# Expert results: written in place and gathered later, or scattered into a table sorted by token

**Trace summary.** One profiled execution on the slowest core, in us unless ns is written; L12 is line 12 of the kernel. 1 busy time (PEld: TensorE's weight loads), 2 busy tenths in 40 slices (PEclk: granted clock), 3 DMA queues, 4 the chain that ended last, 5 costly groups with the idle time before them and its releaser, 6 DMA issues. The chain is left out here.

```text
span 2256.5 us, 41638 instructions
## 1 busy us (share of the span) xinstructions
PE 1785.9 (79%) x12330; PEld 1476.5 (65%) x12330; DVE 1662.7 (74%) x3870; ACT 1137.7 (50%) x2912; POOL 974.2 (43%) x1161
## 2 busy tenths in 40 slices
PE   3999476766988879788587888278888688888999
PEld 1777465654666679688355555178887566657998
DVE  1555799985999868544588888467777599977776
ACT  1333477773666644355355555233333366665555
POOL 0000132322665547300477775467776366642221
PEclk8999689996999989999699999689999899998999
DMA  5000980002000012344200000000000100000000
GB/s 177 1 0 0 335 313 0 0 0 70 1 0 0 0 57 76 104 150 141 74 28 28 27 27 15 19 1 0 0 0 1 38 1 0 0 0 11 19 23 24
DMA packets 90076, 99.42 MB, mean 44 GB/s; under 512 B 6177, under 2 KB 85109, under 8 KB 89973
## 3 DMA queue, kind: packets, MB, share of 16 engines
q1 hardware_dynamic: 83829, 81.38, 10.9%
q0 software_dynamic: 6144, 16.79, 2.3%
HBM read 39.95 MB, written 58.20 MB: 43 GB/s over the span
## 5 line engine op out<-in xcount | busy, mean ns | idle before, releaser
L1379 POOL TENSOR_TENSOR L_prob<-L_raw,L_inv 128x512 f32<-128x512 f32 x192 | 206.2, 1074 | 233.2 <-DVE L_inv L1177 232.6
L1293 ACT ACTIVATE L_pt<-ps 128x512 f32<-128x512 f32 x192 | 114.7, 597 | 150.4 <-PE ps L1014 146.1
L1160 DVE TENSOR_REDUCE L_neg_max<-ps 128x8 f32<-128x616 f32 x192 | 152.4, 794 | 46.7 <-PE ps L998 46.2
L84 PE MATMUL ps<-L3f_xt_hi,L3f_w_hi 128*128 128x256 f32 x512 | 149.4, 292 | 5.5 <-DVE L3f_w_lo L1436 5.5
L2208 ACT ACTIVATE L3f_act<-ps,expert_b 128x256 f32<-128x256 f32 x256 | 107.3, 470 | 91.3 <-PE ps L84 91.3
L1270 ACT ACTIVATE L_raw<-ps,L_neg_max 128x77 f32<-128x77 f32 x384 | 118.6, 337 | 55.6 <-DVE L_neg_max L1160 55.3
L84 PE MATMUL ps<-L3f_xt_lo,L3f_w_hi 128*128 128x256 f32 x512 | 145.5, 284 | 0.0
L84 PE MATMUL ps<-L3f_xt_hi,L3f_w_lo 128*128 128x256 f32 x512 | 145.4, 284 | 0.0
L1390 POOL DMA_INDIRECT w_ffn<-slots,slot_at x64 | 64.3, 1004 | 163.1 <-POOLq L135 152.3
L1014 PE MATMUL ps<-ident,L_prob 128*128 128x128 f32 x768 | 129.0, 292 | 2.5 <-ACT L_pt L1296 2.5
L768 POOL TENSOR_TENSOR L0f_hq<-L0f_h_magic,L0f_magic 128x1024 bf16<-128x1024 f32 x32 | 60.6, 1893 | 143.6 <-ACT L0f_h_magic L715 143.6
(11 more groups left out here) (395 smaller groups left out, 6411.5 us busy)
## 6 DMA issues: line engine op xcount, KB each, us to landing
slots<-zero_rows SPq DMA_DIRECT2D x6, 5760.0 KB, 35.8
w_ffn<-slots SPq DMA_DIRECT2D x39, 256.0 KB, 2.7
slots<-w_ffn SPq DMA_DIRECT2D x39, 256.0 KB, 2.2
x_resid<-in_x SPq DMA_DIRECT2D x1, 4096.0 KB, 17.1
out_x<-x_resid SPq DMA_DIRECT2D x16, 256.0 KB, 2.1
w_ffn<-in_w_t SPq DMA_DIRECT2D x2, 1024.0 KB, 8.9
w_ffn<-in_expert_w SPq DMA_DIRECT2D x2, 1024.0 KB, 6.4
ctx_t<-in_ctx_t SPq DMA_DIRECT2D x1, 1232.0 KB, 5.5
```

The lines of the kernel that those rows point to most:

```text
L84: last = pe.matmul(out, lhs[a], rhs[b], start=start and i == 0, stop=stop and i == 2)
L1160: v.tensor_reduce(nm, sc, X_AXIS, ALU.max, negate=True).then_inc(maxed, 1)
L1293: a.activation(pt[:, m, :, t * P:(t + 1) * P], c.ps[:, PT_BANK + n % 2, :].rearrange("p (i s) -> p i s", i=NP), ACT.Copy).then_inc(pt_done, 1)
L1379: g_.tensor_tensor(prob[:, n, 0:HC * C64].rearrange("p (h s) -> p h s", s=C64), src[:, :, 0:C64], by.broadcast_to([P, HC, C64]), ALU.mult)
```

**Timings so far.**

| what | value |
|---|---|
| time, median of 3 runs | 2257.06 us (2256.56 to 2262.11) |
| profiled execution, its own time | 2258.25 us |
| its span in the trace | 2256.5 us |
| mean granted TensorE clock | 0.922 |
| busy, share of the span | PE 79%, DVE 74%, ACT 50%, POOL 43% |
| routing stage of L1f, 810 to 931 us | DVE busy 99.35 us, POOL 80.94 us |
| expert stage of L1f, 931 to 1076 us | PE 122.89, DVE 59.91, ACT 72.36, POOL 0.00 us |
| L2 attention, 1076 to 1400 us | PE 247.23, DVE 259.38, ACT 158.29, POOL 213.13 us |
| one store of a tile's results (256 KB) | 2.2 us from issue to landing, median |

**Computes.**

```python
x_flat = layernorm(x)                              # 4096 tokens x 256
probs = softmax(x_flat @ router)                   # 8 experts
topk_probs, topk_idx = top_k(probs, 2)
expert_out[e] = (silu(x_flat @ gate[e]) * (x_flat @ up[e])) @ down[e]
x = x + sum_k topk_probs[:, k] * expert_out[topk_idx[:, k]] + shared_experts(x_flat)
x = x + attention_L2(layernorm(x), ctx)
```

**Change tried.** The table's rows get two more elements: twice the token's index, and the row that the token's second choice has. Tokens are scattered with them. In the expert stage VectorE works out from them where each result row belongs (`target`), and GpSimd scatters the result rows by two indirect DMAs per tile into a table sorted by token (`put_rows`); rows of the table that hold no token point past the end and are dropped. The second attention loads each batch's rows by one plain DMA of SyncE (`pick`), those of the first two batches ahead of the weights of the next layer, and GpSimd's steps run as a loop there.

```diff
-        self.slots = nc.dram_tensor("slots", (self.SLOTS, D), F32, kind="Internal").ap()
+        self.slots = nc.dram_tensor("slots", (self.SLOTS, D + 2), F32, kind="Internal").ap()
+        self.results = nc.dram_tensor("results", (2 * B * S, D), F32, kind="Internal").ap()
...
# attention, SyncE
+            def pick(b):
+                if b >= 2:
+                    sp.wait_ge(combined, CH * (b - 1))
+                rows = c.results[b * 2 * S:(b + 1) * 2 * S, :].rearrange("(t p k) d -> p t k d", p=P, k=2)
+                sp.dma_start(c.picked[:, b % 2, :, :].rearrange("p (t k) d -> p t k d", k=2), rows).then_inc(c.picked_in[b % 2], 16)
+
             sp.dma_start(bo_row[:, :], c.io[f"{name}_bias_row"]).then_inc(row_loaded, 16)
+            if combines:
+                pick(0)
+                pick(1)
             prefetch(sp)
+            if combines:
+                for b in range(2, B):
+                    pick(b)
...
# attention, GpSimd
-            def gather(b, i):
...
-                g_.indirect_dma_start(c.picked[:, b % 2, i, :], None, c.slots[:, :], at).then_inc(c.picked_in[b % 2], 16)
...
-            if combines:
-                for i in range(CH):
-                    gather(0, i)
-                for b in range(-LEAD, B + TAIL):
-                    step(b, b % 2)
-            else:
-                batches(g_, step, LEAD, TAIL)
+            batches(g_, step, LEAD, TAIL)
...
# moe_top2, SyncE
-            def store(n):
-                sp.wait_ge(out_done, n + 1)
-                sp.dma_start(rows_of(row[n]), rows_out[:, n % R, :, :]).then_inc(rows_stored[n % R], 16)
...
# moe_top2, VectorE: routing (places), then the expert stage
                 v.tensor_copy(slots[:, b, :], slot[:, :]).then_inc(placed_done, 1)
+                since(v, scattered[b % R], 16 * CH * (b // R))
+                v.tensor_copy(xn[:, b % R, :, D + 1], slot[:, 1:CH:2]).then_inc(placed_done, 1)
...
+            def target(n):
+                v.wait_ge(rows_loaded[n % RI], 16 * (n // RI + 1))
+                since(v, c.put[n % R], 32 * (n // R))
+                v.scalar_tensor_tensor(is_second[:, n % R, :], rows_in[:, n % RI, :, D + 1], row_f[:, n:n + 1], lane[:, :],
+                                       ALU.subtract, ALU.is_equal).then_inc(put_known, 1)
+                v.wait_ge(put_known, 2 * n + 1)
+                v.tensor_tensor(put_at[:, n % R, :], rows_in[:, n % RI, :, D], is_second[:, n % R, :], ALU.add).then_inc(put_known, 1)
+
             for n in range(TILES):
+                target(n)
                 expert_hidden(n)
...
# moe_top2, ScalarE
-                if n >= R:
-                    a.wait_ge(rows_stored[n % R], 16 * (n // R))
+                since(a, c.put[n % R], 32 * (n // R))
...
# moe_top2, GpSimd
             def scatter(b):
+                since(g, scattered[b % R], 16 * CH * (b // R))
+                g.tensor_copy(xn[:, b % R, :, D], ids[:, b * TB:(b + 1) * TB]).then_inc(ids_done, 1)
...
+            def put_rows(n):
+                g.wait_ge(put_known, 2 * (n + 1))
+                g.wait_ge(out_done, n + 1)
+                for t in range(2):
+                    at = bass.IndirectOffsetOnAxis(put_at[:, n % R, t:t + 1], 0)
+                    g.indirect_dma_start(c.results[:, :], at, rows_out[:, n % R, t, :], None, bounds_check=2 * B * S - 1,
+                                         oob_is_err=False).then_inc(c.put[n % R], 16)
...
+            for n in range(TILES):
+                put_rows(n)
+            for i in range(R):
+                g.wait_ge(c.put[i], 32 * len(range(i, TILES, R)))
```

More of the change, by code:

```diff
@@ L115, in __init__ @@
         self.SLOTS, self.CLEARS = 135 * 2 * P, 6
-        self.slots = nc.dram_tensor("slots", (self.SLOTS, D), F32, kind="Internal").ap()
+        self.slots = nc.dram_tensor("slots", (self.SLOTS, D + 2), F32, kind="Internal").ap()
+        self.results = nc.dram_tensor("results", (2 * B * S, D), F32, kind="Internal").ap()
+        self.clear_row = sb("clear_row", [P, D + 2], F32)
+        self.put = [self.sem(f"put{i}") for i in range(3)]
         self.slots_clear = self.sem("slots_clear")
-        self.slot_at, self.coef = sb("slot_at", [P, B, 2 * TB], I32), sb("coef", [P, NT, 2], F32)
+        self.coef = sb("coef", [P, NT, 2], F32)
         self.picked = self.w_ffn[:, 4608:4608 + 2 * 2 * TB * D].rearrange("p (r i d) -> p r i d", r=2, i=2 * TB)
@@ L1187, in combine @@
             def combine(b, p):
-                v.wait_ge(c.picked_in[p], b * 8 * CH + (2 - p) * 8 * CH)
+                v.wait_ge(c.picked_in[p], (b + 2 - p) * 8)
                 for k in range(2):
@@ L1399, in step @@
                     scale(f, q, 0)
-                if combines:
-                    gather(b + 3, 0)
                 if exists(g):
                     diag(g, p)
-                if combines:
-                    gather(b + 3, 1)
                 if exists(f):
                     scale(f, q, 1)
-                if combines:
-                    gather(b + 3, 2)
                 if exists(g):
                     repeat(g, p)
-                if combines:
-                    gather(b + 3, 3)
                 if exists(f):
                     scale(f, q, 2)
-            if combines:
-                for i in range(CH):
-                    gather(0, i)
-                for b in range(-LEAD, B + TAIL):
-                    step(b, b % 2)
-            else:
-                batches(g_, step, LEAD, TAIL)
+            batches(g_, step, LEAD, TAIL)
 def split_weights(v, a, raw, hi, lo, n, pieces, hi_done, split_done, chosen=None):
@@ L1472, in moe_top2 @@
         earlier, every = sb("earlier", [P, P], BF16), sb("every", [P, P], BF16)
-        levels, steps, upper = sb("levels", [1, PER_E]), sb("steps", [1, TILES]), sb("upper", [1, E, E])
+        levels, steps, upper = sb("levels", [P, PER_E]), sb("steps", [P, TILES]), sb("upper", [P, E, E])
         run, bases = sb("run", [P, E]), sb("bases", [P, E])
@@ L1476, in moe_top2 @@
         rstd, shift = sb("rstd", [P, 2, TB]), sb("shift", [P, 2, TB])
-        xn = sb("xn", [P, R, TB, D])
+        xn, ids = sb("xn", [P, R, TB, D + 2]), sb("ids", [P, NT])
         xt = [sb("xt_hi", [P, 2, KC, S], F32R), sb("xt_lo", [P, 2, KC, S], F32R)]
@@ L1484, in moe_top2 @@
         place, placed, slot = sb("place", [P, TB, E]), sb("placed", [P, CH, E]), sb("slot", [P, CH])
-        slots, coef = c.slot_at, c.coef
+        slots, coef = sb("slots", [P, B, CH], I32), c.coef
+        put_at, is_second, lane = sb("put_at", [P, R, 2], I32), sb("is_second", [P, R, 2]), sb("lane", [P, 2])
         gate, hid = sb("gate", [P, 2, S]), sb("hid", [P, 2, S])
         hid_s = [sb("hid_hi", [P, 2, S], F32R), sb("hid_lo", [P, 2, S], F32R)]
[L1488 to L1492, removed]
+        count, filled, tiles_of = sb("count", [P, E]), sb("filled", [P, E, PER_E]), sb("tiles_of", [P, E])
+        summed, ends, gaps = sb("summed", [P, E, E]), sb("ends", [P, E]), sb("gaps", [P, E])
+        past, skipped = sb("past", [P, TILES, E]), sb("skipped", [P, TILES, E])
+        expert_f, row_f = sb("expert_f", [P, TILES]), sb("row_f", [P, TILES])
+        expert_at, row_at = sb("expert_at", [P, TILES], I32), sb("row_at", [P, TILES], I32)
         gate_e, hid_e = sb("gate_e", [P, 2, 2, F]), sb("hid_e", [P, 2, 2, F])
         ht = [sb("ht_hi", [P, 2, ROWS], F32R), sb("ht_lo", [P, 2, ROWS], F32R)]
-        rows_in = c.w_ffn[:, 0:RI * 2 * D].rearrange("p (r t d) -> p r t d", r=RI, t=2)
-        rows_out = c.w_ffn[:, RI * 2 * D:(RI + R) * 2 * D].rearrange("p (r t d) -> p r t d", r=R, t=2)
+        IN = RI * 2 * (D + 2)
+        rows_in = c.w_ffn[:, 0:IN].rearrange("p (r t d) -> p r t d", r=RI, t=2)
+        rows_out = c.w_ffn[:, IN:IN + R * 2 * D].rearrange("p (r t d) -> p r t d", r=R, t=2)
         every_done, one_hot_done = sem("every_done"), sem("one_hot_done")
@@ L1507, in moe_top2 @@
         tabled = sem("tabled")
-        rows_loaded, rows_stored = [sem(f"rows_loaded{i}") for i in range(RI)], [sem(f"rows_stored{i}") for i in range(R)]
+        rows_loaded, put_known, ids_done = [sem(f"rows_loaded{i}") for i in range(RI)], sem("put_known"), sem("ids_done")
         row_turned, row_hi_done, row_lo_done = sem("row_turned"), sem("row_hi_done"), sem("row_lo_done")
@@ L1513, in moe_top2 @@
         RANK = 2 * TB + 5
-        PLACE = 5
-        TABLE = 13
+        PLACE = 6
+        TABLE = 14
         def since(eng, s, n):
@@ L1532, in _ @@
             sp.wait_ge(w_split, len(PIECES))
-            row = {}
             def load(n):
-                row[n] = sp.value_load(row_at[0:1, n:n + 1], min_val=0, max_val=c.SLOTS - ROWS)
+                row = sp.value_load(row_at[0:1, n:n + 1], min_val=0, max_val=c.SLOTS - ROWS)
                 since(sp, row_turned, n - RI + 1)
-                sp.dma_start(rows_in[:, n % RI, :, :], rows_of(row[n])).then_inc(rows_loaded[n % RI], 16)
-            def store(n):
-                sp.wait_ge(out_done, n + 1)
```

(38 more changed lines are left out.)

**Outcome.** Run time went up by 0.58%.

| | median, us | lowest to highest | runs |
|---|---|---|---|
| before | 2257.10 | 2256.56 to 2262.11 | 4 |
| after | 2271.62 | 2269.69 to 2272.99 | 4 |

The ratio is 1.0058, with a 95% interval of 1.0045 to 1.0072: the kernel became slower by some 14 us. The profiled execution after has a span of 2269.0 us at a mean granted clock of 0.918, so the two traces differ by 12.5 us.

A forecast was written before the change was run, and what follows sets the result against it. In the expert stage TensorE, VectorE and ScalarE were taken to pass a tile every 3.48 us, hiding GpSimd's writes. The sum was 2257 + 2 + 1.5 - 5.3 - 2.6, about 2253 us, between 2241 and 2264.

The forecast's parts named there:

- Expert stage, predicted 0 us: Expert stage: GpSimd's 2.7 us of issuing fits into 3.48 per tile, and landing hides in VectorE's 1.41 us idle: 0 us.
- strongest way to the other side: Expert stage: indirect writes land 1.5 us later than the scatters did, some 0.4 us per tile over 39 tiles, 2268 us.
- End of the layer, predicted +1.5 us: Expert layer's end: last writes land some 4 us after their copy, the store took 2.2; coefficients hide part: +1.5 us.
- Routing, predicted +2 us: Routing stage: one more small VectorE copy ahead of a subtraction TensorE awaits 16 times, estimated 0.15 us each: +2 us.
- Second attention, predicted -5.3 and -2.6 us: Second attention: VectorE's waits for gathered data go, -5.3 us at the start; later -3.6, of which perhaps 1 comes back.

**Why the prediction was wrong.**

The forecast was 2253 us, between 2241 and 2264; the kernel took 2271.62. The main cause is that the change keeps GpSimd issuing DMAs to the end of the expert layer. The drain of its DMA queue at the end of the block, which had run under the expert stage, now takes 7.08 us with every engine waiting: the gap between the layers' operations on VectorE went from 0.96 to 9.62 us. With the drain alone left out the gap was 2.45 us. That kernel's time, 2268.84 us, doesn't show it clear of noise, and the expert stage of its profiled execution was 4.9 us longer. With the waits taken out of that stage by five buffers instead of three, the kernel took 2267.41 us, and 2261.01 when the drain was left out too. The second cause is VectorE's wait for landed writes in the expert stage, 3.1 us. What brought the rest isn't explained: in three places TensorE was at 1.2 GHz for longer, which goes with an estimated 7 us (1.6 in the routing, 1.2 at the start of the expert stage, 4.5 in L3), about as much as the drain.

- **Expert stage, predicted 0 us: wrong.** The step took a tile's writes as landed 4.2 us after its copy, with 5.7 allowed until the product behind the targets. The landing was sized right at its median, 2.4 us, but it is 2.9 for the second write of a tile and up to 3.8, and the first write starts 0.83 us after the copy's end, for which the step had some 0.1. VectorE's targets start 5.1 us after that copy at the median and up to 6.2, so that in many tiles no slack is left. VectorE waited for landing 32 times in 39 tiles, 30.1 us, partly in place of its wait for ScalarE, and the time from the copy to the product grew from 5.63 to 5.96 us. That way is passed once in three tiles, which gives an estimate of 0.11 us per tile; from the third gate to the last the stage took 128.7 us for 125.5. With five buffers instead of three it took 125.7, and the kernel 2267.41 us. Another 1.2 us of the stage's 4.4 fall between its first two gates, before any wait for a landing, with TensorE at 1.2 GHz for 17.1 us instead of 10.2. The prediction had late landings as its strongest way to the other side (1.5 us later, 0.4 us per tile, 2268 us). The mechanism held, but by its own numbers the 0.4 us come once in three tiles and not in each, so that it alone doesn't reach the measured time.

  The Trainium skill, "DMA: Bandwidth & Descriptors", section "Anatomy of one DMA — SWDGE (gpsimd) path", has a fit of about 2.0 us plus the bytes over 436e3; for the 128 KB of one write that is an estimate of 2.3 us. The trace is close to it at the median, 2.4, and 1.5 us above it at its slowest, 3.8.

- **End of the layer, predicted +1.5 us: the step that cost most.** It counted the landing of the last writes, hidden in part by the coefficients, and had no term for the drain. The way from the last gate to the next layer's first operation grew by 8.7 us, from 7.8 to 16.5. With the drain left out, and every write still awaited, it took 9.3 us: 1.5 more than before, what the step had for landing. The other 7.2 us are the drain. In the kernel before, with GpSimd only made to wait for the last tile, the gap rose from 0.96 to 3.52 us and the time by 3.4 us (2261.42 for 2258.03).

- **Routing, predicted +2 us: the size was low.** TensorE's wait for VectorE there grew by 1.5 us, about as said, but the first gate came 4.2 us later after the layer's start. Of these, 3.4 us lie in the sixteen batches: VectorE's last subtraction there starts 130.5 us after the layer's start, where it was 127.1. TensorE was granted 1.2 GHz in three short stretches of them instead of two. A batch with such a stretch took 8.6 us where others took some 7, so an estimated 1.6 us of the 3.4 go with it. From the first load of a tile to the first gate it took 0.7 us more.

- **Second attention, predicted -5.3 and -2.6 us: the first is shown, the second isn't.** From the layer's first operation to the first combine it took 5.5 us instead of 10.9, so -5.4, and 5.3 to 5.5 in the other three kernels with the change. From there to the last combine it took 286.9 instead of 289.3, so -2.4; but in those three, with the same attention, it took 288.3 to 289.0, only 0.3 to 1.0 less than before.

- **L3: not in the sum, +4.5 us.** In the profiled execution TensorE stayed at 1.2 GHz for 17.1 us instead of 6.8, after the same work. It was so in all four kernels that hold the change, where the layer took 276.1 to 276.4 us, and not in the two that don't (271.8). What decides it is open; no run separates it from the change.

The parts of the traces sum to 12.5 us: +4.2 + 4.4 + 8.7 in the expert layer, -7.7 in the second attention, +4.5 in L3, and -1.7 in the rest. Leaving out the drain and giving five buffers in place of three brought the kernel to 2261.01 us, 10.6 less than with the change as it was and still 0.2% [0.06%, 0.34%] above the kernel before. What is left is the later first gate and L3's clock, together more than the second attention gains.

**What to carry to other kernels.**

Before giving an idle engine work at the end of a stage, ask what it does at the stage's border. GpSimd's queue drain costs nothing while other engines work, and up to its full length when GpSimd is the last to end, and no busy row shows it; look for a wait on a sequencer at the first operation of the next block. Where a wait for DMAs goes by a ring of buffers, compare the allowance with the slowest landing plus the time from the awaited event to the issue, not with the median, and count a shortfall once per turn of the ring: here two more buffers took the whole wait away.

**What the runs showed of the hardware.**

- Counted from the end of GpSimd's last operation or from its own start, whichever is later, the drain of GpSimd's queue at a block's end took 5.3 us in four places with 64 indirect DMAs since the last drain, 7.1 us in four with 142, and under 0.1 us with none. How long ago the last DMA was made no difference: 5.30 us right behind the scatters of the routing and 5.28 with them 150 us back; 7.08 us right behind the last writes and 7.1 with them some 325 us back. So it isn't a wait for data still under way. That its length goes with the number of DMAs fits all of these, but 64 and 142 are the only numbers seen.
- From the end of the copy that GpSimd waits for to the start of its indirect DMA 0.83 us passed, and 0.30 us between the two DMAs of a tile.
- Indirect writes of 128 KB, issued two per tile, landed between 2.1 and 3.8 us after issue, with a median of 2.4.
- TensorE's clock fell to 1.2 GHz at the same point of L3 in the kernels with and without the change, and came back after 17.1 us in the one and 6.8 us in the other.
